# Sorting only the front halves of runs, a gated layer with the second weights stationary on column halves, and a graph product on two row halves

### What is the reference?

```python
h = h + attn(layernorm(h))                     # 8 sequences of 512
# graph layer: 262144 edges drawn over 16384 nodes, of which 4096 are tokens here
hg = (x_flat @ W_gat).reshape(M, HEADS, NUM_EXPERTS)
e = leaky_relu(a_src[src] + a_dst[dst]); ee = exp(e - e_max[dst])
alpha = ee / segment_sum(ee, dst)[dst]
agg = segment_sum(hg[src] * alpha, dst) + b_gat
...
# last layer: 8 experts of 256 hidden, top 2 by gate
for e in range(E):
    hid = gelu(xf @ W1[e] + b1[e])
    out = out + w_dense[:, e:e + 1] * (hid @ W2[e] + b2[e])
```

### What does the change do?

Sorting: the first 28 stages, which sort runs of 128 keys, stay on all 2048 keys of a partition. From then on only the first 64 keys of each run are merged (34 stages over 1024 keys, two operations of 512 pairs each), and the other 64 are copied aside by ScalarE. They are used only if a run holds more than 64 edges to these tokens. More of the stages are placed before and after attention than was the case. Index work is on the 1024 front keys.

Graph product: odd and even tiles use the two row halves of the array, with the weights held in both halves, and write two banks.

Gated layer: the second weights are stationary, 128 x 64, one block of hidden units on each column half of the array, and 512 tokens move. The result has the model columns on partitions, so VectorE adds the bias as a column and multiplies by a gate that is the same on every partition. For that the gates are turned, written to DRAM, and read back broadcast to 128 partitions, 2 MB for a chunk. The sum over experts is turned back by TensorE with a stacked identity, which also adds the two column halves, and each chunk's rows are written out on their own.

In the core of the diff, what is left out is buffers, waits and counters:

```diff
...
-        w_gat_s = sb("w_gat_s", [D, GC])
+        w_gat_s = sb("w_gat_s", [P, GC])
...
+        HC = EC // 2
+        RUN, FRONT = 128, 64
+        backs = key_a.rearrange("p (k m) -> p k m", m=RUN)[:, :, FRONT:RUN]
+        backs_kept = e_idx[:, 1, HC:EC].bitcast(F32)
+        shorter, sorted_key = key_b[:, 0:HC], key_b[:, HC:EC]
+        spare = key_c[:, 0:HC]
...
+        CHUNK = TB * E1 * P
+        gate_t = big[:, 0:T * E1]
+        gate_bc = [x.rearrange("p (t e n) -> p t e n", t=TB, e=E1)
+                   for x in (big[:, 4096:4096 + CHUNK], arena[:, 0:CHUNK])]
+        acc_t = arena[:, CHUNK:CHUNK + 2 * CH].rearrange("p (a n) -> p a n", a=2)
+        mo_t = arena[:, CHUNK + 2 * CH:CHUNK + 4 * CH].rearrange("p (a n) -> p a n", a=2)
...
+            sp.wait_ge(sem("gate_turned"), 1)
+            sp.dma_start(tab_gate.rearrange("(a n) p -> n a p", a=2),
+                         gate_t.rearrange("n (a p) -> n a p", a=2)).then_inc(sem("gate_out"), 16)
+            sp.wait_ge(sem("gate_out"), 16)
+            def gates_of(c):
+                rows = tab_gate[c * TB * E1:(c + 1) * TB * E1, :].rearrange("(a t e) n -> a t e n", a=1, e=E1)
+                for i, e in enumerate((0, E1 // 2)):
+                    sp.dma_start(gate_bc[c % 2][:, :, e:e + E1 // 2, :],
+                                 rows[:, :, e:e + E1 // 2, :].broadcast_to([P, TB, E1 // 2, P]))\
+                      .then_inc(sem(f"gates_in{c % 2}{i}"), 16)
+            def rows_out(c):
+                sp.wait_ge(sem("moe1_chunk"), c + 1)
+                sp.dma_start(out.rearrange("s (q p) d -> p (s q) d", p=P)[:, c * TB:(c + 1) * TB, :],
+                             h[:, c * TB:(c + 1) * TB, :]).then_inc(sem("out_written"), 16)
+            gates_of(0)
+            gates_of(1)
+            for c in range(2, NC):
+                sp.wait_ge(sem("moe1_summed"), c - 1)
+                gates_of(c)
+                rows_out(c - 2)
+            rows_out(NC - 2)
+            rows_out(NC - 1)
+            sp.wait_ge(sem("out_written"), 16 * NC)
...
-            SORT = [(size, m) for k in range(1, EC.bit_length()) for size in (1 << k,)
+            RUNS = [(size, m) for k in range(1, RUN.bit_length()) for size in (1 << k,)
                     for m in (1 << j for j in reversed(range(k)))]
+            MERGES = [(size, m) for k in range(FRONT.bit_length(), HC.bit_length()) for size in (1 << k,)
+                      for m in (1 << j for j in reversed(range(k)))]
+            SORT = RUNS + MERGES
+            def halves_of(v, m):
+                x = v.rearrange("p (k u m) -> p k u m", u=2, m=m)
+                return x[:, :, 0, :], x[:, :, 1, :]
             def sort_stage(n):
                 size, m = SORT[n]
-                cur, nxt = (key_a, key_b) if n % 2 == 0 else (key_b, key_a)
-                x, y = (v.rearrange("p (k u m) -> p k u m", u=2, m=m) for v in (cur, nxt))
-                lo, hi = x[:, :, 0, :], x[:, :, 1, :]
+                later_n = n - len(RUNS)
+                if later_n < 0:
+                    cur, nxt = (key_a, key_b) if n % 2 == 0 else (key_b, key_a)
+                else:
+                    cur, nxt = (sorted_key, shorter) if later_n % 2 == 0 else (shorter, sorted_key)
+                if later_n == 0:
+                    x = key_a.rearrange("p (k u r) -> p k u r", u=2, r=RUN)
+                    lo, hi = x[:, :, 0, 0:FRONT], x[:, :, 1, 0:FRONT]
+                else:
+                    lo, hi = halves_of(cur, m)
                 lo2, hi2 = (lo[:, :, ::-1], hi[:, :, ::-1]) if 2 * m == size and m > 1 else (lo, hi)
-                dve.tensor_tensor(y[:, :, 0, :], lo, hi2, ALU.min)
-                seq_(dve.tensor_tensor(y[:, :, 1, :], hi, lo2, ALU.max))
+                least, most = halves_of(nxt, m)
+                dve.tensor_tensor(least, lo, hi2, ALU.min)
+                seq_(dve.tensor_tensor(most, hi, lo2, ALU.max))
+                if later_n == -1:
+                    dve.memset(flags[:, 14:15], 0.0).then_inc(sem("runs_sorted"), 1)
...
-            EARLY, TURNING, LATE = 4, 4, 3
-            LEFT = len(SORT) - EARLY - TURNING - LATE - T
+            EARLY, TURNING, LATE = 4, 6, 6
             sorted_ = [0]
             def sort_stages(n):
                 for _ in range(n):
                     sort_stage(sorted_[0])
                     sorted_[0] += 1
+            def work(n):
+                return n + min(n, len(RUNS))
+            WITH_ATT = work(len(SORT) - LATE) - work(EARLY + TURNING)
+            def sort_until(part, parts):
+                while (work(sorted_[0]) - work(EARLY + TURNING)) * parts < part * WITH_ATT:
+                    sort_stages(1)
...
-                sort_stages(2)
+                sort_until(2 * i + 1, 2 * PAIRS)
                 if i >= 1:
                     att_add(i - 1)
-                sort_stages((i + 1) * LEFT // PAIRS - i * LEFT // PAIRS)
+                sort_until(2 * i + 2, 2 * PAIRS)
...
-            dve.tensor_scalar(key_b, key_a, 0.0, None, ALU.is_lt)
-            seq_(dve.tensor_scalar(key_c, key_a, float(N), None, ALU.is_lt))
-            dve.tensor_reduce(n_valid[:, 0, 0:1], key_b, AX, ALU.add)
-            dve.tensor_reduce(n_valid[:, 0, 1:2], key_c, AX, ALU.add)
-            seq_(dve.tensor_scalar(e_idx[:, 0, :], key_a, float(N * N), float(N * N), ALU.add, ALU.min))
-            seq_(dve.tensor_scalar(e_idx[:, 1, :], e_idx[:, 0, :], 12, None, ALU.logical_shift_right))
+            assert len(RUNS) % 2 == 0 and len(MERGES) % 2 == 0 and sorted_[0] == len(SORT)
+            dve.tensor_scalar(shorter, sorted_key, 0.0, None, ALU.is_lt)
+            seq_(dve.tensor_scalar(spare, sorted_key, float(N), None, ALU.is_lt))
+            dve.tensor_reduce(stat[:, 6, 0:1], backs[:, :, 0], AX, ALU.min)
+            dve.tensor_reduce(n_valid[:, 0, 0:1], shorter, AX, ALU.add)
+            seq_(dve.tensor_reduce(n_valid[:, 0, 1:2], spare, AX, ALU.add))
+            seq_(dve.tensor_scalar(stat[:, 6, 1:2], stat[:, 6, 0:1], float(N), float(EC), ALU.is_lt, ALU.mult))
+            seq_(dve.tensor_scalar(n_valid[:, 0, 0:2], n_valid[:, 0, 0:2], stat[:, 6, 1:2], float(EC), ALU.add, ALU.min))
+            seq_(dve.tensor_scalar(e_idx[:, 0, 0:HC], sorted_key, float(N * N), float(N * N), ALU.add, ALU.min))
+            seq_(dve.tensor_scalar(e_idx[:, 1, 0:HC], e_idx[:, 0, 0:HC], 12, None, ALU.logical_shift_right))
             dve.tensor_scalar(lohi_i[:, 0, :], e_idx[:, 1, 0:FC], P - 1, None, ALU.bitwise_and)
             dve.tensor_scalar(lohi_i[:, 1, :], e_idx[:, 1, 0:FC], 7, None, ALU.logical_shift_right)
-            seq_(dve.tensor_scalar(e_idx[:, 0, :], e_idx[:, 0, :], N - 1, None, ALU.bitwise_and))
+            seq_(dve.tensor_scalar(e_idx[:, 0, 0:HC], e_idx[:, 0, 0:HC], N - 1, None, ALU.bitwise_and))
...
-            seq_(dve.tensor_copy(hg[:, :, :].rearrange("p t c -> p (t c)"), bank[2][:, :]))
+            hg_2 = hg[:, :, :].rearrange("p (t u) c -> p u t c", u=2)
+            for u in range(2):
+                ins = dve.tensor_copy(hg_2[:, u], bank[2 + u][:, 0:T // 2 * GC].rearrange("p (t c) -> p t c", c=GC))
+            seq_(ins)
...
-            mlp_sum(h, b2_all[:, (E0 + 1) * D:NB2], E1, True, "moe1")
-            dve.memset(flags[:, 12:13], 0.0).then_inc(sem("h_final"), 1)
+            dve.memset(flags[:, 12:13], 0.0).then_inc(sem("gate_made"), 1)
+            loaded(dve, "moe1_w_in")
+            def moe1_expert(g):
+                c, e = divmod(g, E1)
+                dve.wait_ge(sem("moe1_out"), g + 1)
+                dve.wait_ge(sem(f"gates_in{c % 2}{2 * e // E1}"), 16 * (c // 2 + 1))
+                if e == 0 and c >= 2:
+                    dve.wait_ge(sem("moe1_fin"), c - 1)
+                dst = acc_t[:, c % 2, :] if e == 0 else mo_t[:, g % 2, :]
+                dve.scalar_tensor_tensor(out=dst.rearrange("p (t n) -> p t n", t=TB),
+                                         in0=bank[OUT_T[g % 3]][:, :].rearrange("p (t n) -> p t n", t=TB),
+                                         scalar=b2_t[:, e:e + 1], in1=gate_bc[c % 2][:, :, e, :],
+                                         op0=ALU.add, op1=ALU.mult).then_inc(sem("moe1_gated"), 1)
+                dve.wait_ge(sem("moe1_gated"), g + 1)
+                if e >= 1:
+                    seq_(dve.tensor_tensor(acc_t[:, c % 2, :], acc_t[:, c % 2, :], dst, ALU.add))
+                if e == E1 - 1:
+                    dve.memset(flags[:, 15:16], 0.0).then_inc(sem("moe1_summed"), 1)
+            def moe1_rows(c):
+                rows = h[:, c * TB:(c + 1) * TB, :]
+                dve.wait_ge(sem("moe1_fin"), c + 1)
+                dve.tensor_tensor(rows, rows, tiles(bank[7][:, 0:TB * D]), ALU.add).then_inc(sem("moe1_chunk"), 1)
+            for g in range(NC * E1):
+                moe1_expert(g)
+                if g % E1 == 3 and g > E1:
+                    moe1_rows(g // E1 - 1)
+            moe1_rows(NC - 1)
...
+            act.wait_ge(sem("runs_sorted"), 1)
```

(131 more changed lines are left out.)

### What does the profiler show before the change?

One profiled execution on the slowest core, in us unless ns is written; L12 is line 12 of the kernel. 1 busy time (PEld: TensorE's weight loads), 2 busy tenths in 40 slices (PEclk: granted clock), 3 DMA queues, 4 the chain that ended last, 5 costly groups with the idle time before them and its releaser, 6 DMA issues.

```text
span 1086.9 us, 12061 instructions
## 1 busy us (share of the span) xinstructions
PE 799.2 (74%) x4519; PEld 583.7 (54%) x4522; DVE 737.8 (68%) x1227; ACT 358.9 (33%) x681; POOL 181.9 (17%) x233
## 2 busy tenths in 40 slices
PE   0956777765828989997619627599565859999996
PEld 0742555644626665666507526366434627777775
DVE  3967999999958999997477862467825154444443
ACT  0115222222335444444024320123253424444442
POOL 3000000000047777777400000000000000000000
PEclk9656566665557999999769855555588569999999
DMA  7300000000051011111100000000000000000001
GB/s 203 61 0 1 0 1 0 1 1 0 1 21 8 8 9 9 8 9 8 6 0 1 1 0 1 0 1 1 0 1 1 1 0 2 1 1 1 1 1 39
DMA packets 32361, 11.08 MB, mean 10 GB/s; under 512 B 27378, under 2 KB 31794, under 8 KB 31922
## 3 DMA queue, kind: packets, MB, share of 16 engines
q1 hardware_dynamic: 27186, 8.67, 4.4%
q0 software_dynamic: 5120, 1.65, 2.3%
HBM read 8.80 MB, written 1.51 MB: 9 GB/s over the span
## 4 chain that ended last, share of the span: by engine, by line
PE 48%; DVE 21%; POOL 16%; issue 8%; ACT 5%; DMA 1%; DVEq 0%; POOLq 0%; ACTq 0%
PE bank L1182 28%; PE bank L1415 15%; POOL arena L390 10%; POOL x L390 6%; DVE arena L508 3%; DVE arena L507 2%; PE bank L1193 2%; DVE mx L592 2%; DVE tmp L455 1%; DVE stat L450 1%; PE bank L1472 1%; DVE stat L459 1%; ACT xT L1040 1%; ACT xT L1039 1%; DVE xn L465 1%
## 5 line engine op out<-in xcount | busy, mean ns | idle before, releaser
L1415 PEld LDWEIGHTS bank<-w,spread 128*128 128x128 f32 x1280 | 148.9, 192 | 62.2 <-DVE mout L907 52.6
L1415 PE MATMUL bank<-w,spread 128*128 128x64 f32 x1280 | 159.6, 278 | 2.9 <-ACT spread L1145 2.7
L1145 ACT ACTIVATE spread<-bank,b 128x512 f32<-128x512 f32 x160 | 100.9, 683 | 130.5 <-PE bank L1182 130.4
L390 POOL DMA_INDIRECT arena<-tab_src,e_idx x104 | 110.7, 1064 | 31.7 <-issue 31.7
L907 DVE TENSOR_TENSOR mout<-bank,b_all 128x256 f32<-128x256 f32 x96 | 40.6, 423 | 110.1 <-PE bank L1415 109.7
L1182 PE MATMUL bank<-xn,spread 128*128 128x64 f32 x256 | 56.2, 411 | 49.4 <-ACT spread L1077 49.4
L1182 PE MATMUL bank<-xT,w 64*128 64x512 f32 x320 | 90.6, 645 | 0.0
L1182 PEld LDWEIGHTS bank<-xn,spread 128*128 128x128 f32 x256 | 53.2, 317 | 66.7 <-ACT spread L1077 66.7
L507 DVE TENSOR_TENSOR arena<-arena 128x1024 f32<-128x1024 f32 x66 | 80.6, 1221 | 1.2
L508 DVE TENSOR_TENSOR arena<-arena 128x1024 f32<-128x1024 f32 x66 | 80.4, 1218 | 0.0
L1352 PE MATMUL bank<-spread 128*128 128x320 f32 (+10 forms) x240 | 66.8, 438 | 15.1 <-DVE spread L818 15.1
(11 more groups left out here) (307 smaller groups left out, 1402.0 us busy)
## 6 DMA issues: line engine op xcount, KB each, us to landing
spread<-in_x SPq DMA_DIRECT2D x1, 2048.0 KB
e_idx<-in_L_ffn_edge_index SPq DMA_DIRECT2D x1, 2048.0 KB, 12.1
arena<-tab_src,e_idx POOLq DMA_INDIRECT x104, 2.7
w<-in_L_ffn_W SPq DMA_DIRECT2D x3, 512.0 KB, 7.8
out_h<-h SPq DMA_DIRECT2D x1, 1024.0 KB, 6.2
x<-tab_src,e_idx POOLq DMA_INDIRECT x56, 2.4
w<-in_L_ffn_W SPq DMA_DIRECT2D x3, 128.0 KB, 7.8
tab_src<-src_rows SPq DMA_DIRECT2D x1, 320.0 KB, 8.7
```

The lines of the kernel that those rows point to most:

```text
L390: pool.indirect_dma_start(out=src_w(c // G)[:, c % G, :], out_offset=None, in_=tab_src, in_offset=bass.IndirectOffsetOnAxis(ap=e_idx[:, 0, ...
L1145: act.activation(hid[:, g % 4, :], bank[UP[g % 4]][:, :], ACT.Gelu, bias=b1[:, s:s + 1])\
L1415: ins = pe.matmul(o[:, t * D:(t + 1) * D], hid[:, g % 4, t * P:(t + 1) * P], w2[:, s, :], start=(k == 0 and t == 0), stop=(k == HB - 1), s ...
```

### How fast was the old version?

| | |
|---|---|
| time, median of 3 | 1090.62 us (1090.32 to 1093.13) |
| profiled execution | 1088.71 us, span 1086.9 us |
| busy PE / PEld | 799.2 us (74%) / 583.7 us (54%) |
| busy DVE | 737.8 us (68%) |
| busy ACT / POOL | 358.9 us (33%) / 181.9 us (17%) |
| mean granted TensorE clock | 0.753 |
| DMA | 11.08 MB, mean 10 GB/s |
| chain that ended last | PE 48%, DVE 21%, POOL 16%, issue 8%, ACT 5% |

### What was expected?

Took VectorE to bound attention and the graph product (TensorE becoming as long in attention), and TensorE the gated layer. Savings 36 + 5 + 42 = 83 us take 1090.6 to 1008 us, 8 in 10 between 988 and 1032.

### Faster or slower?

The kernel now needs 6.8% less time.

| | before | after |
|---|---|---|
| time, median of 3 | 1090.62 us (1090.32 to 1093.13) | 1017.89 us (1013.58 to 1021.11) |
| profiled execution, span | 1088.71 us, 1086.9 us | 1013.58 us, 1011.5 us |
| ratio | | 0.9324, 95% interval 0.9264 to 0.9383 |

The kernel is 72.7 us faster by the medians, 75.4 us by the two traces (the trace of after is of the fastest of its three executions). First the page of the kernel after: its span and busy times.

The account below looks back on a forecast made before the run.

Parts of the forecast that it names:

- The gated layer saves 42 us: Gated layer, 881 to 1079 us: second products side by side on column halves save 54 us, net 42 after added costs.
- Attention saves 36 us: Attention, 104 to 263 us: less sorting drops VectorE from 153 to about 107 us; stretch about 123 us, saving 36.
- TensorE's granted clock, 0.60 in attention, makes it as long as VectorE: Attention: TensorE's 112 us at clock 0.60 becomes as long as VectorE's about 107 us, and the two wait for each other.
- The graph product saves 5 us, with VectorE as the limit before and after: Graph product, 277 to 302 us: index work on half the columns, row halves side by side; VectorE remains the limit, 5 us.
- The other stages stay: Edge gathers, attention over buckets and other layers: claimed to stay as they were, with no saving or loss.
- The gates' loads could set the pace: Gated layer, strongest way to slower: at half of 131 GB/s gate loads take 256 us, kernel about 1125 us; slower 0.03.

### Why was the prediction right in its total, and which step missed?

The forecast was 1008 us (988 to 1032) and the kernel took 1017.9 us, 73 us less than before. **The main cause is that the gated layer's second products now run side by side on the two column halves of TensorE:** the layer saved 47.7 of the 75.4 us between the two traces. With the second weights stationary, an expert's two second products for a chunk of 512 tokens (four records, as a float32 product is two) take 1.08 us; with the same operands and both products on one column half they took 1.93 us, the layer 207.4 instead of 157.6 us and the kernel 1067 us.

The exchange of what is stationary gave nothing by itself: the layer took 205.3 us with the hidden values stationary, and an expert's second products 1.93 us in that form too. The two forms spend the 1.93 us differently. With the hidden values stationary, the products load 128 columns for every 64 that move, and the loads were busy 119.1 us beside products of 127.7 us. With the weights stationary on one column half the loads were busy 29.8 us, but a product fills 64 of the 128 columns, and 512 tokens move through them. What the exchange does is to make the product 64 columns wide, so that two of them fit side by side. That the loads set the pace of the first form is a reading of these busy times; no run shows it.

Point by point:

- *The gated layer saves 42 us.* The mechanism held, and the layer saved 47.7 us by the traces; with the layer of before put back the kernel took 1064.6 us, about 47 more than with the new one. It had been sized a little low. An expert went from 2.99 us (1.93 for the second products and 1.06 until the next could start) to 2.07 us, so 64 of them take 132 us and not the forecast 142: the forecast took 4 us off its sum of busy times for overlap, and the records overlap by 11 us (73.9 and 69.7 us of busy time in 132). The summing products cost 8.8 us (8 forecast) and the first wait for gates left TensorE idle for 3.7 us (6 forecast), as three experts' products covered the rest of the gates' 8.7 us through DRAM. That the second products would cost as much as the first, by the pairs on row halves that already overlapped, was right: 69.7 and 73.9 us. The Trainium skill's TensorEngine Tiling (Array Packing), under Key Properties, says that "Different tiles can execute LdWeights and Matmul in parallel"; this case agrees, 1.08 against 1.93 us. The same page of the Trainium skill, under When to Use Tiling, couples the exchange of stationary and moving operand with column tiling where the moving side has 64 columns or fewer, as it had before the change (64); the run on one column half bears out that the two belong together.
- *Attention saves 36 us.* **This step failed:** it saved 24.6 us, and 22.2 and 19.0 us in the traces of two variants that change the gated layer alone. VectorE's busy time fell by 51 us in the stretch, even more than the 46 forecast, but the length of the stage was taken from two sums of busy time, 107 us of VectorE and 112 us of TensorE, as if the two would interleave to about 123 us, 11 us above the longer sum. Instead the stage took 135 us in which neither engine was full: VectorE was busy 75% of it, and TensorE 97.5 us, at a granted clock of 0.69 where the forecast's 112 us were at 0.60. The order of the work did not allow the overlap. Attention handles two tiles of 128 tokens at a time, and such a pair is a ring, in which each step waits for the one before: maximum, exponential, copy, output products, addition, second half of the sorting, next maximum. Before the change each part of the sorting was long enough to cover the products, and VectorE waited 3.0 us for them in all. With the sorting halved, in a pair read from the trace the first part ended 2.5 us before the products did, and the wait grew to 31.1 us. With all of a pair's sorting moved in front of the addition, and nothing else changed, the wait fell to 5.8 us, attention from 142.3 to 117.6 us, and the kernel to 989.3 us. Counted from 104 us, as the forecast counts, that is 110.6 us, close to VectorE's own work and less than the forecast 123. So the work was sized well, and the dependence was missed.
- *TensorE's granted clock, 0.60 in attention, makes it as long as VectorE.* It mattered only inside the ring: 9.67 us for a pair with the products at 0.50 of the clock, 8.00 us at 1.00. With the sorting in front of the addition a pair took 7.3 us at either.
- *The graph product saves 5 us, with VectorE as the limit before and after.* The stretch saved 4.1 us. VectorE is the limit now, busy 19.6 of the 20.5 us that it takes, but was not quite the limit before: VectorE was the busier engine, yet it stood 0.74 us for TensorE's last products. So shorter index work alone would have left TensorE's products where they ended, and the row halves had a part in the saving. Neither was run alone; this part rests on the traces.
- *The other stages stay.* They gave back 1.0 us on balance: the stretch of the edge gathers and the layers up to the next turn of rows came out 3.6 us shorter, that turn 2.8 us longer by its place in the chain, at a granted clock of 0.50 where the kernel before had 0.59, and what lies between it and the gated layer 1.8 us longer. Why they differ no run shows.
- *The gates' loads could set the pace.* They did not: a chunk takes 17.6 us, and its transfers land about 8 us after their issue. The layer's 119 GB/s kept the DMA engines busy 0.37 of the time, so the 131 GB/s of the write that ended the kernel before, which the forecast took for the rate, was no upper limit.

The steps sum to the total: 24.6 + 4.1 - 1.0 + 47.7 = 75.4 us by the traces, against 36 + 5 + 42 = 83 forecast. That the total came within 10 us is partly luck: attention fell 11 us short, and the gated layer gave 6 us more than forecast.

### What carries over to other kernels?

When filler work is cut on an engine that takes part in a ring across engines, do not size the stage by busy times. Write down one turn of the ring from the timeline, see which filler stands in parallel with the others' work and which stands in series, and place what is left of it in parallel; here the two orders of the same work in attention differ by 24.7 us.

A product whose output is 64 wide can be turned so that its 64-wide operand is stationary. It then fills half of TensorE's columns, and here that alone gained nothing: 1.93 us either way. The gain came with the second product on the other column half, 1.08 us for both, which was worth all that the gated layer saved.
